# Nine batches routed inside the attention steps, seven among the expert pairs, with ScalarE making the rows of even steps

**Profile.** One profiled execution on the slowest core, in us unless ns is written; L12 is line 12 of the kernel. 1 busy time (PEld: TensorE's weight loads), 2 busy tenths in 40 slices (PEclk: granted clock), 3 DMA queues, 4 the chain that ended last, 5 costly groups with the idle time before them and its releaser, 6 DMA issues.

```text
span 584.6 us, 14520 instructions
## 1 busy us (share of the span) xinstructions
PE 560.2 (96%) x4641; PEld 487.7 (83%) x4641; DVE 314.6 (54%) x876; ACT 312.6 (53%) x438; POOL 291.5 (50%) x262
## 2 busy tenths in 40 slices
PE   7899998999789999999999999999999999999995
PEld 6687787888678898789889888988988899897883
DVE  2489887988888866833433433343343334333332
ACT  2687987788845555444453544445354444534442
POOL 3039898989878676542333243233324323333323
PEclk8999999999989999999999999999999999999998
DMA  7656888686524444533233323323332332322322
GB/s 231 197 169 184 281 254 260 221 273 195 179 67 145 86 95 115 157 54 66 38 48 49 56 40 48 66 39 48 50 54 40 48 66 40 47 42 44 53 33 27
DMA packets 52372, 61.49 MB, mean 105 GB/s; under 512 B 7633, under 2 KB 46161, under 8 KB 52305
## 3 DMA queue, kind: packets, MB, share of 16 engines
q1 hardware_dynamic: 34368, 38.15, 22.1%
q0 software_dynamic: 13296, 18.23, 18.5%
q10 hardware_dynamic: 4640, 4.20, 2.1%
HBM read 36.90 MB, written 23.66 MB: 104 GB/s over the span
## 4 chain that ended last, share of the span: by engine, by line
PE 69%; POOL 16%; issue 4%; DVE 4%; SPq 2%; DMA 2%; ACT 2%; POOLq 0%; DVEq 0%; ACTq 0%
PE psum L951 38%; PE psum L983 23%; POOL rows_by_expert L573 6%; PE psum L960 4%; POOL arena L583 4%; PE psum L867 3%; POOL rstd L553 2%; POOL xn2r L592 2%; DMA xa<-in_x 1%; POOL var_eps L550 1%; POOL xn2r L589 1%; POOL var_eps L551 1%; PE psum L969 1%; SPq L438 1%; DMA rows_by_expert<-xn2r,slot_i 0%
## 5 line engine op out<-in xcount | busy, mean ns | idle before, releaser
L615 POOL DMA_INDIRECT out<-w_in,id_s x71 | 130.1, 1833 | 233.8 <-ACT w_in L770 127.1
L951 PE MATMUL psum<-arena,w_hi 128*128 128x256 f16 x1408 | 212.6, 274 | 2.8 <-ACT arena L701 1.4
L951 PEld LDWEIGHTS psum<-arena,w_hi 128*128 x1408 | 137.9, 98 | 20.0 <-issue 3.4
L951 PE MATMUL psum<-arena,w_lo 128*128 128x256 f16 x704 | 134.9, 273 | 0.0
L701 ACT ACTIVATE arena<-psum 128x1024 f16<-128x1024 f16 (+1 forms) x39 | 36.9, 947 | 101.3 <-PE psum L867 101.2
L1388 DVE SCALAR_TENSOR_TENSOR arena<-psum,h_unit,arena 128x1280 f32<-128x1280 f32 x32 | 49.6, 1550 | 63.5 <-PE psum L951 63.5
L573 POOL DMA_INDIRECT rows_by_expert<-xn2r,slot_i x64 | 72.4, 1131 | 18.2 <-issue 17.6
L951 PEld LDWEIGHTS psum<-arena,w_lo 128*128 x704 | 69.1, 98 | 8.3
L823 PE MATMUL psum<-arena 128*128 128x264 f32 x256 | 64.5, 397 | 2.5 <-DVE halves L1059 2.2
L746 ACT ACTIVATE arena<-psum,w_unscale 64x256 f32<-64x256 f32 x32 | 15.0, 467 | 87.4 <-PE psum L951 85.6
L983 PE MATMUL psum<-w_hi,arena 128*128 x396 | 59.1, 273 | 1.0 <-ACT arena L760 1.0
(11 more groups left out here) (194 smaller groups left out, 853.9 us busy)
## 6 DMA issues: line engine op xcount, KB each, us to landing
xa<-rows_by_expert SPq DMA_DIRECT2D x71, 136.0 KB, 2.2
w_in<-in_W1T SPq DMA_DIRECT2D x8, 704.0 KB, 4.7
w_in<-in_W2T SPq DMA_DIRECT2D x8, 640.0 KB, 5.0
w_in<-in_W3T SPq DMA_DIRECT2D x8, 640.0 KB
arena<-in_ctxT SPq DMA_DIRECT2D x16, 256.0 KB, 5.9
xa<-in_x SPq DMA_DIRECT2D x16, 256.0 KB, 6.1
out<-xa ACTq DMA_DIRECT2D x16, 256.0 KB, 4.8
out<-w_in,id_s POOLq DMA_INDIRECT x71, 4.3
```

Of the source, the lines that this page charges most:

```text
L615: pool.indirect_dma_start(out=out[:, :], out_offset=bass.IndirectOffsetOnAxis(ap=id_s[:, t8:t8 + 1], axis=0), in_=y_s[:, t8 % 4, :], in_of ...
L951: ins = pe.matmul(flat_ps[:, j * N2:(j + 1) * N2], w12[w_part][:, c, bass.ds(e * (2 * H) + j * P, P)], xg_t[:, k, x_part, c, :], start=(q ...
```

**Starting point.**

| what | value |
|---|---|
| time, median of 3 | 585.61 us (585.31 to 588.14) |
| profiled execution: its time, its span | 586.38 us, 584.6 us |
| busy share TensorE, VectorE, ScalarE, GpSimd | 96%, 54%, 53%, 50% |
| 20 to 60 us: busy TensorE, VectorE, ScalarE, GpSimd | 36.94, 33.19, 32.99, 20.52 us |
| 60 to 100 us | 37.81, 33.01, 33.07, 34.96 us |
| 100 to 140 us | 38.66, 34.35, 33.92, 36.77 us |
| 140 to 180 us (last steps, first pair) | 35.55, 35.15, 26.92, 33.62 us |
| 180 to 200 us (pairs) | 18.91, 15.80, 10.02, 15.49 us |
| 240 to 280 us (pairs) | 38.64, 19.03, 18.16, 14.37 us |
| 320 to 400 us (pairs) | 80.00, 29.76, 35.68, 27.43 us |
| granted TensorE clock, mean | 0.991 |

**Computes.**

```python
# x, ctx: 16 batches x 256 tokens x 256, float32; 8 experts, hidden size 704, TOP_K = 2
def attention(q, c, wq, wk, wv):         # called with q = ctx, c = layernorm(x)
    Q = einsum('bld,dh->blh', c, wq)
    K = einsum('bld,dh->blh', q, wk)
    V = einsum('bld,dh->blh', q, wv)
    return softmax(einsum('bch,bqh->bcq', Q, K), axis=2) @ V

def experts(x, Wg, W1, W2, W3):          # called with layernorm(x)
    xt = x.reshape(B * S, D)
    topk_scores, topk_idx = top_k(xt @ Wg.T, TOP_K)
    gate = silu(einsum('td,ehd->teh', xt, W1))
    up = einsum('td,ehd->teh', xt, W2)
    y = einsum('teh,edh->ted', gate * up, W3)
    w = einsum('tke,tk->te', one_hot(topk_idx, E), topk_scores)
    return einsum('te,ted->td', w, y)

x = x + tanh(g_xattn[0]) * attention(ctx, layernorm(x), wq, wk, wv)
x = x + tanh(g_ffn[0]) * experts(layernorm(x), Wg, W1, W2, W3)
```

**Modification.** The batches routed inside the steps become nine, at steps 2, 3, 4, 6, 7, 8, 10, 11 and 12, all ranked and placed there; all nine are counted at step 13, and ten pairs are fixed from that count. Seven batches are routed among pairs 0 to 6. In even steps ScalarE makes the normalised rows (after VectorE's `centre_rows`), and GpSimd only splits them, after its scatter of the batch before. VectorE takes the second moments of the first pair's batch at the start of step 15. At step zero ScalarE squares the first weights after the copies of z and of the gate product, and takes tanh after that.

```diff
@@ -60,29 +60,30 @@
     BANK = 512
     ARENA = 6192
     XR = D + E
-    COUNTED = 8
+    COUNTED = 9
     COUNT_STEP = 13
     WARM = 40
     ROWS = 3
     PAIRS = 32
     SINGLES = MOE_TILES - 2 * PAIRS
     SLOTS = PAIRS + SINGLES
-    EARLY = 8
+    EARLY = 10
     LATE_PAIRS = PAIRS - EARLY
     LATE = LATE_PAIRS + SINGLES
-    AT_STEP = {2: 0, 3: 1, 5: 2, 6: 3, 8: 4, 9: 5, 11: 6, 12: 7, 14: 8, 15: 9}
-    AT_PAIR = {0: 10, 1: 11, 2: 12, 3: 13, 4: 14, 5: 15}
+    AT_STEP = {2: 0, 3: 1, 4: 2, 6: 3, 7: 4, 8: 5, 10: 6, 11: 7, 12: 8}
+    AT_PAIR = {0: 9, 1: 10, 2: 11, 3: 12, 4: 13, 5: 14, 6: 15}
     IN_STEPS = len(AT_STEP)
     STEP_OF = {m: n for n, m in AT_STEP.items()}
+    UNROLL = 10
...
-    UNROLL = 8
@@ -386,6 +387,14 @@
             return (STEP_OF[m] + 1) % 2 if m < IN_STEPS else (m + 1) % 2
+        def by_scalar(m):
+            return m >= IN_STEPS or STEP_OF[m] % 2 == 0
+        def shifts_made(m):
+            return sum(by_scalar(i) for i in range(m + 1))
         def rstd_made(m):
             return STEP_OF[m] + 1 if m < IN_STEPS else B + 1 + m - IN_STEPS
@@ -577,12 +586,13 @@
             def low_rows(m):
                 r = m % ROWS
-                pool.wait_ge(s_rstd, rstd_made(m))
-                at_least(pool, s_xn2, m)
-                for t in range(KT):
-                    ins = pool.tensor_scalar(xn2f[:, t, :], xa[:, x_at(m) + t, 0:D], mv2[:, m % 2, t, 0:1],
-                                             rstd[:, half_of(m), t:t + 1], ALU.subtract, ALU.mult)
-                ins.then_inc(s_xf, 1)
+                if not by_scalar(m):
+                    pool.wait_ge(s_rstd, rstd_made(m))
+                    at_least(pool, s_xn2, m)
+                    for t in range(KT):
+                        ins = pool.tensor_scalar(xn2f[:, t, :], xa[:, x_at(m) + t, 0:D], mv2[:, m % 2, t, 0:1],
+                                                 rstd[:, half_of(m), t:t + 1], ALU.subtract, ALU.mult)
+                    ins.then_inc(s_xf, 1)
                 pool.wait_ge(s_xf, m + 1)
                 if m >= ROWS:
                     pool.wait_ge(s_scat[(m - ROWS) % 2], 16 * KT * TOP_K * ((m - ROWS) // 2 + 1))
@@ -595,12 +605,15 @@
             for n in range(-1, B):
                 if live(n + 1):
                     deviations(n)
-                if n in AT_STEP:
+                late = n in AT_STEP and by_scalar(AT_STEP[n])
+                if n in AT_STEP and not late:
                     low_rows(AT_STEP[n])
                 if n == B - 1:
                     second_deviations(IN_STEPS)
                 if n - 1 in AT_STEP:
                     scatter(AT_STEP[n - 1])
+                if late:
+                    low_rows(AT_STEP[n])
             pool.wait_ge(s_dummy, 16)
@@ -618,8 +631,6 @@
             for i in range(SLOTS + 1):
                 if i + 1 in AT_PAIR:
                     second_deviations(AT_PAIR[i + 1])
-                if i == 0:
-                    scatter(IN_STEPS - 1)
                 if i == 1:
                     for k in range(2):
                         pool.wait_ge(s_x2st[k], 16 * (B // 2))
@@ -653,7 +664,7 @@
             def norm_rows(m):
-                act.wait_ge(s_shift, m - IN_STEPS + 1)
+                act.wait_ge(s_shift, shifts_made(m))
                 at_least(act, s_xn2, m)
                 for t in range(KT):
                     ins = act.activation(xn2f[:, t, :], xa[:, x_at(m) + t, 0:D], ACT.Identity,
@@ -702,14 +713,14 @@
             for n in range(-1, B):
                 k, e = n % 2, n // 2
-                if n == 0:
-                    gates_of_branches()
                 if live(n):
                     act.wait_ge(s_z, n + 1)
                     act.activation(z_s[:, :, 0:S], z_ps, ACT.Copy).then_inc(s_z_copied, 1)
                     if n == 0:
                         act.wait_ge(s_wvg, 1)
                         act.activation(wv_s[:, :, D:D + E], wvg_ps, ACT.Copy).then_inc(s_wvg_copied, 1)
+                        squares(0)
+                        gates_of_branches()
                     act.wait_ge(s_v, n + 1)
                     act.activation(v_s[:, k], v_ps, ACT.Copy, scale=tanh_g[:, 0:1]).then_inc(s_v_copied, 1)
                 if live(n - 1):
@@ -731,7 +742,9 @@
                     high3(e)
                 if n == B - 1:
                     copy_turned(0, 0)
-                if live(n + 1):
+                if n in AT_STEP and by_scalar(AT_STEP[n]):
+                    norm_rows(AT_STEP[n])
+                if n >= 0 and live(n + 1):
                     squares(n + 1)
@@ -834,7 +847,7 @@
                 pe.wait_ge(s_rcopy, m + 1)
                 pe.wait_ge(s_seen1, m + 1)
                 at_least(pe, s_place, m)
-                dst = step_rank_ps if m < IN_STEPS - 1 else rank_ps
+                dst = step_rank_ps if m < IN_STEPS else rank_ps
                 pe.matmul(dst, before[:], mask[:].rearrange("p t e -> p (t e)"), start=True, stop=False)
                 pe.matmul(dst, ones[:], seen[:, m % 2].rearrange("p t e -> p (t e)"),
                           start=False, stop=True).then_inc(s_rank, 1)
@@ -846,8 +859,6 @@
                 product(o_ps, probs_t, v_s[:, m % 2], tiles=(0,))
                 pe.wait_ge(s_half, min(m + 2, B))
-                if m == B - 1:
-                    pe.wait_ge(s_place, IN_STEPS)
                 if m + 1 == COUNT_STEP:
                     pe.wait_ge(s_plan, 1)
                 product(o_ps, probs_t, v_s[:, m % 2], tiles=(1,)).then_inc(s_pv, 1)
@@ -1010,10 +1021,8 @@
                             to_hidden(range(4), expert[u], k)
                             pe.wait_ge(s_v_copied, B)
                             pe.wait_ge(s_half3, E)
-                            pe.wait_ge(s_place, IN_STEPS - 1)
+                            pe.wait_ge(s_place, IN_STEPS)
                             to_hidden(range(4, KF), expert[u], k)
-                            pe.wait_ge(s_x2, B - 1)
-                            rank(IN_STEPS - 1)
                             pe.wait_ge(s_lo12, 2 * E)
                             to_hidden(range(KF, KH), expert[u], k).then_inc(s_g, 1)
                             values(B - 1)
@@ -1140,7 +1149,7 @@
             def slots(m):
                 k = m % 2
                 dve.wait_ge(s_rank, m + 1)
-                src = step_rank_ps if m < IN_STEPS - 1 else rank_ps
+                src = step_rank_ps if m < IN_STEPS else rank_ps
                 dve.tensor_tensor(place[:], src.rearrange("p (t e) -> p t e", t=KT),
                                   region_of[:].unsqueeze(1).to_broadcast([P, KT, E]), ALU.add).then_inc(s_place, 1)
                 dve.wait_ge(s_place, m + 1)
@@ -1324,6 +1333,8 @@
                     dve.tensor_copy(wv_t, wvt_ps).then_inc(s_wvt_copied, 1)
                 if live(n + 2):
                     first_moments(n + 2)
+                if n == B - 1:
+                    second_moments(IN_STEPS)
                 if n + 1 in AT_STEP and AT_STEP[n + 1] < n - 1:
                     second_moments(AT_STEP[n + 1])
                 if live(n):
@@ -1341,6 +1352,8 @@
                     dve.wait_ge(s_ssq3, e + 1)
                     scales(halves[:, 2:3, e], ssq3_ps, w_scale[:, 1:2], s_half3, s_scale3, e)
                 if n in AT_STEP:
+                    if by_scalar(AT_STEP[n]):
+                        centre_rows(AT_STEP[n])
                     choose(AT_STEP[n])
                 if n == B - 1:
                     lo12(n)
@@ -1355,7 +1368,6 @@
                     if k == 1:
                         lo3(e)
             units()
-            second_moments(IN_STEPS)
             held = [dve.alloc_register(f"expert_{u}") for u in range(UNROLL)]
             expert = {}
@@ -1408,20 +1420,17 @@
                 k = k4 % 2
                 at = i
                 m = AT_PAIR.get(at, None)
-                if at == 0:
-                    slots(IN_STEPS - 1)
                 if at + 1 in AT_PAIR and at >= 0:
                     second_moments(AT_PAIR[at + 1])
-                if at == 0:
-                    mixed(i, expert[u])
-                    residual(B - 1)
                 if m is not None:
                     centre_rows(m)
                     high_rows(m)
                     choose(m)
                 if on(i):
-                    if pair(i) and at > 0:
+                    if pair(i):
                         mixed(i, expert[u])
+                    if at == 0:
+                        residual(B - 1)
                     weights_and_rows(i, j, k4, expert[u])
                     combined(i, expert[u])
                     if at == 0:
```

More of the change, by code:

```diff
@@ L80, in gated_cross_attention_and_experts @@
     assert EARLY * N2 <= TOP_K * S * COUNTED - E * (N2 - 1) and len(AT_PAIR) + 2 <= EARLY
-    assert 2 * LATE >= 2 * LATE_PAIRS + SINGLES + E - 1 and PAIRS == 4 * EARLY and EARLY == 8
+    assert 2 * LATE >= 2 * LATE_PAIRS + SINGLES + E - 1 and EARLY == UNROLL
+    assert max(AT_STEP) == COUNT_STEP - 1 and IN_STEPS == COUNTED
```

(1 more changed line is left out.)

**Estimate beforehand.** TensorE was taken to bound the attention steps (busy 38.7 of 40 us, GpSimd 36.8), so only its waits could be won: 585.6 - 1.6 (gather) - 1.5 (scales) - 1.0 (pairs) + 1.0 (ScalarE's rows) = 582.5 us, range 578.5 to 586.5.

**Outcome.** New time over old: 1.0099, so slower.

| kernel | median us (lowest to highest) | ratio to the kernel before (95% interval) |
|---|---|---|
| before | 586.25 (584.73 to 588.14) | |
| changed | 591.42 (590.01 to 595.03) | 1.0099 (1.0074 to 1.0124) |

The change made the kernel slower: by 1.0% as the ratio says, by 5.2 us (0.9%) between the medians. The profiled execution took 591.35 us with a span of 589.6 us, 5.0 us more than before.

What follows compares the result with a forecast made beforehand.

Steps and rivals of the forecast that it cites:

- GpSimd relieved of six batches' rows: In the steps: GpSimd loses 6 x 3.0 us of row work, ScalarE gains 6 x 1.2 us in even steps.
- The map of early pairs: At the first pair's gather: with GpSimd relieved the map, not the last counted scatter, decides; about 1.6 us of waiting go.
- TensorE's waits for VectorE's weight scales: In the steps: VectorE waits 6.8 us for GpSimd's deviations, TensorE 2.2 us for the scales; 1.5 us taken as gone.
- ScalarE's row work ahead of the odd steps: In odd steps: it delays ScalarE's squares of W3, for which TensorE already waits 2.5 us; 1.0 us lost in all.
- a slower kernel by this path: Slower case: no ScalarE slack ahead of odd steps, 1.2 us shows in each of six (+7 us), 4 us gains fall short; 588.6 us.
- 1.0 us to be gained in the pairs: In the pairs: no routing in steps 14 and 15, no batch 9 leftover, rank no longer holds TensorE; about 1.0 us gained.
- The order of ScalarE at step zero: ScalarE's reordering, placed by the prediction at step one: taken as zero effect.

**Why the prediction was wrong.**

The forecast was 582.5 us, a gain of 0.5%, with a range of 578.5 to 586.5; the kernel took 591.42 us, 1.0% more than before. The parts of the change pull against each other: ScalarE's rows in even steps, put alone into the kernel before, take 0.5% off (582.32 us, ratio 0.9951), and the new schedule of batches with GpSimd's rows adds 2.4% (601.05 us, 1.0242). They do not simply add up: on top of the new schedule ScalarE's rows are worth 1.4%. The prediction priced the relief of GpSimd and gave the new schedule of the steps no cost.

**The main cause, missed altogether: the new schedule was taken to cost the steps nothing.** Batch 2 is routed in step 4, while its residual (the attention's result, which must be in x before its variance is known) is only added in step 3. GpSimd goes through its instructions in order, and its deviations for batch 2 (1/sqrt of the variance) stand ahead of the rows of batch 1 and the scatter of batch 0. So it was idle for 4.64 us with work ready behind, and the backlog stretched steps 5 to 7 from 27.2 to 32.7 us. Making the rows of batch 1 ahead of that wait, and nothing else, took the changed kernel from a ratio of 1.0099 to 1.0035; routing batch 2 one step later took it to 1.0039. The intervals (1.0005 to 1.0065 and 1.0019 to 1.0059) lie below the changed kernel's (1.0074 to 1.0124). That is 0.6 of the 1.0% lost; between the medians the loss fell from 5.2 to 2.2 and 2.1 us. "PSUM — Partial Sum Buffer" of the Trainium skill (Engine vs sequencer instructions) states that the queues of ScalarE, VectorE and GpSimd are strict FIFO; by that rule the ready rows could not pass the wait, and the trace agrees: nothing of GpSimd runs between 48.46 and 53.10 us.

**GpSimd relieved of six batches' rows, 6 x 3.0 us: the sum was about right, partly by luck, and its place was not.** GpSimd's busy time fell by 17.9 us (291.5 to 273.6). Its row instructions alone fell by 22.7 us (30.1 to 7.4), as the rows of a seventh batch went too, and its splits took 6.2 us more (19.7 to 25.9). A sum over the phase says nothing of when the work may start, and work saved after 60 us does not pay for idle time at 50 us.

**The map of early pairs was to decide the start of the first gather, with 1.6 us gained: missed.** The map stood at 156.56 us and the last counted scatter landed at 159.55 us, so the scatter still decided, now that of the ninth batch, and TensorE waited 1.5 us instead of 2.2. With ScalarE's rows alone and eight counted batches the wait was 0.4 us, so the reasoning fits that kernel, but not the gain: TensorE then stood 0.54 and 1.92 us for ScalarE right behind it, against 0.87 us before.

**TensorE's waits for VectorE's weight scales, 1.5 us of them to go: missed.** VectorE's own waits for GpSimd's deviations did fall, from 6.8 to 2.3 us. But TensorE waited 2.0 us for the scales after 2.2 before, as VectorE was held by GpSimd's late deviations (2.3 us) and by the late scatter (2.7 us in two waits, not there before). With ScalarE's rows alone it fell to 0.5 us.

**ScalarE's row work ahead of the odd steps, 1.0 us lost: less in the old schedule, more in the new.** The wait for the squares of W3 went from 2.5 to 2.9 us, in the changed kernel and with ScalarE's rows alone. The new schedule shows more: with the rows of batch 1 made first, steps 5, 7 and 11 took 9.82 us each, and in each of them ScalarE's rows start 1.7 us after TensorE's first product, just ahead of the squares of the step's W1 or W2 that TensorE needs. With batch 2 routed at step 5, so that no such rows stand ahead of step 5's squares, that step took 8.95 us. The prediction also named a slower kernel by this path, 1.2 us in each of six steps and 588.6 us in all. The time did end on that side, but this was not the main cause: as a whole, ScalarE's row work was a gain.

**1.0 us to be gained in the pairs: too high.** From the start of step 15 to the end 0.4 us were gained. The waits for the rank (0.55 and 1.09 us) fell to 0.17 us, but TensorE stood 1.27 instead of 0.56 us at the start of pair one, 1.70 instead of 1.36 us behind the making of the later map, and 1.21 and 1.00 us at the start of pairs ten and thirty. The changed kernel reloads the experts' numbers every ten pairs instead of every eight (`UNROLL` in the diff); the kernel before has no such gap at its reloads. Why ten and thirty and not twenty is not known.

**The order of ScalarE at step zero (the prediction says step one), taken as zero: open.** The new order let TensorE start step 1 at 17.28 instead of 20.13 us, but VectorE waited for the same load of x (20.3 us) in both, so TensorE stood 3.7 us, its granted clock then fell to 0.50 (1.2 GHz) from 24 to 30 us, and step 2 began 1.25 us later than before. The old order alone made no gain that could be measured (1.0114, 1.0082 to 1.0147); with the rows of batch 1 made first the ratio went from 1.0035 to 1.0008, with intervals that overlap.

**What stays open.** With the rows of batch 1 first and the old order at step zero the kernel is level with the one before (1.0008) and 0.57% above ScalarE's rows alone (0.9951). The traces show steps 5, 7 and 11 at 9.82, 9.82 and 9.83 us there, against 8.95, 9.04 and 8.95 us with ScalarE's rows alone, and the gaps of 1.20 and 1.0 us at pairs ten and thirty. In steps 3, 9 and 13 ScalarE's rows start 0.9 to 1.1 us after the first product instead of 1.7, and these steps took 9.26, 9.05 and 9.07 us; why ScalarE is later in the other three is not shown. No run isolated the gaps in the pairs.

**What to carry to other kernels.**

Before work is moved to an earlier step, ask of each engine that goes in order what the new wait will stand in front of: here an engine with work ready stood idle for 4.64 us, and the steps behind it took 5.5 us longer. A change of many parts is priced part by part: here ScalarE's rows alone were worth 0.5%, and the rest cost nearly five times that. An engine made to start sooner need not gain if its next operand arrives at the same time as ever.

**What the runs showed of the hardware.**

- TensorE's granted clock followed an idle stretch. After it had stood 3.7 us up to 24.7 us, the clock was 0.50 (1.2 GHz) from 24 to 30 us, and eight float32 matmuls took 3.89 us instead of 2.05. In the kernel before, idle stretches of under 1 us near there left it at 1.00. In the run with the rows of batch 1 first, TensorE stood 2.05 us up to 23.07 us; the clock was 0.53 from 24 to 30 us, and the same eight matmuls took 3.89 us.
- The same GpSimd instruction took longer or shorter by what ran beside it: the power of 128x4 elements took 1.03 us at 45.6 us and 2.46 us at 54.7 us, the latter with VectorE's L1095 beside it for 1.6 us, which has two SBUF inputs. The same holds at 36.5 us, where it took 2.46 us beside L1095.
